# Feed-forward phases with attention products in column tiles of 32, masks ahead of the scores and projections in three fp32r passes

### What does this kernel compute?

```python
def shift_token(t):                       # second half of the features, one token later
    t1, t2 = jnp.split(t, 2, axis=-1)
    t2 = jnp.pad(t2, ((0, 0), (1, 0), (0, 0)))[:, :-1]
    return jnp.concatenate([t1, t2], axis=-1)

def _layer(x, ...):                       # DIM 128, 8 heads of 64, window 64, sequence 256, DEPTH 2
    h = shift_token(x)
    q, k, v = jnp.split(h @ wqkv, 3, axis=-1)            # wqkv 128 x 1536
    q = l2norm(to_heads(q)) * qs
    k = l2norm(to_heads(k)) * ksc
    q, k = rotary_xpos(q, k)
    o = local_attention(q, k, to_heads(v))               # softmax over i - 64 <= j <= i, scores x 8
    x = x + o @ wo
    h = layernorm(shift_token(x)) * lg + lb
    a, g = jnp.split(h @ w1 + b1, 2, axis=-1)            # hidden 341
    return x + (a * gelu(g)) @ w2 + b2

x = L0_attn_x                             # 16 sequences x 256 tokens x 128, fp32
x = x + 0.5 * _L0_ffn_ref(_layernorm(x), ...)            # two of the layers above
x = x + _L0_attn_ref(_layernorm(x), ...)                 # 16 heads, ALiBi
x = x + 0.5 * _L0_ffn_ref(_layernorm(x), ...)
x = x + 0.5 * _L1_ffn_ref(_layernorm(x), ...)            # one of 8 experts per token
x = x + _L1_attn_ref(_layernorm(x), ...)                 # linear attention
x = x + 0.5 * _L1_ffn_ref(_layernorm(x), ...)
```

### What was edited?

- The attention product and its denominators use column tiles of 32: four heads side by side, V in two halves of 32 columns each. The denominators then fill 256 columns of a bank instead of 512, and the rows of `wo` are loaded in the matching order.
- In the bf16 scores all masks are issued ahead of all products; in the transposed scores the offsets and masks of the first two groups are issued ahead of the products of both. The waits for the banks move with them.
- The q, k and v projections use three fp32r matmuls in place of one fp32 matmul (high x high, high x low, low x high). The weights are split once on VectorE, the activations of each item on GpSimd.
- The expert weights are loaded after the second feed-forward phase instead of during it, because their buffer now overlaps others, and VectorE waits for them later.

```diff
-        rec = work[1][:, 4608:5632].rearrange("p (a n) -> p a n", a=2)
+        rec = work[1][:, 4608:5120].rearrange("p (a n) -> p a n", a=2)
...
-        ew = sb("expert_w", [P, NE, EW])
...
+        hh = [sb(f"h_hi{n}", [P, T], F32R) for n in range(2)]
+        hl = [sb(f"h_lo{n}", [P, T], F32R) for n in range(2)]
...
-            fw = sb("ffn_w", [P, DEPTH, FW], F32, ffn_only)
+            fw = sb("ffn_w", [P, DEPTH, FW - 3 * INNER], F32, ffn_only)
+            qw_hi = sb("qkv_w_hi", [P, DEPTH, 3 * INNER], F32R, ffn_only)
+            qw_lo = sb("qkv_w_lo", [P, DEPTH, 3 * INNER], F32R, ffn_only)
...
+        ew = sb("expert_w", [P, NE, EW])
...
-        o1, o2, o3 = 3 * INNER, 3 * INNER + 4 * P, 3 * INNER + 4 * P + 2 * HC * P
+        o1, o2, o3 = 0, 4 * P, 4 * P + 2 * HC * P
...
+        raw_qkv = work[1][:, 6 * INNER:12 * INNER].rearrange("p (l n) -> p l n", l=2)
...
             for l in range(DEPTH):
-                sp.dma_start(fw[:, l, 0:o1], io["wqkv"][l]).then_inc(w_loaded, 16)
+                sp.dma_start(raw_qkv[:, l, :], io["wqkv"][l]).then_inc(w_loaded, 16)
                 r = rest[l]
-                sp.dma_start(r[:, 0:4 * P].rearrange("p (c n) -> p c n", c=4),
-                             io["wo"][l].rearrange("(c p) n -> p c n", p=P)).then_inc(w_loaded, 16)
+                for h in range(HEADS):
+                    g, q = h // 4, h % 4
+                    sp.dma_start(r[32 * q:32 * q + 32, 2 * g * P:(2 * g + 2) * P].rearrange("p (z n) -> p z n", z=2),
+                                 io["wo"][l][h * DH:(h + 1) * DH, :].rearrange("(z p) n -> p z n", z=2)).then_inc(w_loaded, 16)
                 for g in range(2):
                     a = o2 - o1 + g * HC * P
...
-            sp.wait_ge(x_done, SEQS * 2)
+            sp.wait_ge(x_done, SEQS * 3)
...
 
+                def split_h(i):
+                    l, s = layer_of(i)
+                    if l == 0:
+                        pool.wait_ge(f_y0, 2 * (f * SEQS + s + 1))
+                    else:
+                        pool.wait_ge(f_res2, i - SEQS + 1)
+                    free(pool, f_qk, 3 * (i - 1))
+                    pool.tensor_copy(hh[i % 2][:, :], Y[:, s, 0:T]).then_inc(f_h, 1)
+                    pool.wait_ge(f_h, 2 * i + 1)
+                    pool.tensor_tensor(hl[i % 2][:, :], Y[:, s, 0:T], hh[i % 2][:, :].bitcast(F32), ALU.subtract)\
+                        .then_inc(f_h, 1)
...
+                    if k + 1 < ITEMS:
+                        split_h(i + 1)
...
                 def recips(i, a):
                     act.wait_ge(f_den, 2 * i + a + 1)
-                    link(act.activation(rec[:, a, :], PS[:, (3, 0)[a], :], ACT.Ln))
+                    link(act.activation(rec[:, a, :], PS[:, (3, 0)[a], 0:T], ACT.Ln))
                     act.activation(rec[:, a, :], rec[:, a, :], ACT.Exp, scale=-1.0).then_inc(f_rec, 1)
...
+            dve.wait_ge(w_loaded, 16 * N_W * DEPTH)
             for l in range(DEPTH):
                 dve.wait_ge(lbw, l + 1)
                 link(dve.tensor_tensor(b1[:, l, :], b1[:, l, :], R[0][:, l, 0:2 * HC], ALU.add))
+                link(split(qw_hi[:, l, :], qw_lo[:, l, :], raw_qkv[:, l, :]))
                 w1r = rest[l][:, o2 - o1:o3 - o1]
                 last = dve.tensor_scalar(w1r, w1r, lng[:, l:l + 1], None, ALU.mult)
                 if l < DEPTH - 1:
@@ -853,8 +873,8 @@
                 def o_norm(i, a):
                     dve.wait_ge(f_o, 2 * i + a + 1)
                     dve.wait_ge(f_rec, 2 * i + a + 1)
-                    dve.tensor_tensor(OT[:, 2 * a:2 * a + 2, :].rearrange("p c t -> p (c t)"), PS[:, (4, 2)[a], :],
-                                      rec[:, a, :], ALU.mult).then_inc(f_on, 1)
+                    dve.tensor_tensor(OT[:, 2 * a:2 * a + 2, :], PS[:, (4, 2)[a], :].rearrange("p (z t) -> p z t", z=2),
+                                      rec[:, a, :].unsqueeze(1).to_broadcast([P, 2, T]), ALU.mult).then_inc(f_on, 1)
 
                 def cosines(i, t):
...
+                dve.wait_ge(ew_loaded, 16 * N_EW)
                 weights(n * ROWS)
                 for k in range(ROWS + 3):
...
-            dve.wait_ge(ew_loaded, 16 * N_EW)
...
+            def three(out, hi, lo, w_hi, w_lo):
+                pe.matmul(out, hi, w_hi, start=True, stop=False)
+                pe.matmul(out, hi, w_lo, start=False, stop=False)
+                return pe.matmul(out, lo, w_hi, start=False, stop=True)
 
...
                     l, s = layer_of(i)
                     if t == 0:
-                        pe.wait_ge(*((f_y0, 2 * (f * SEQS + s + 1)) if l == 0 else (f_res2, i - SEQS + 1)))
+                        pe.wait_ge(f_h, 2 * i + 2)
                         free(pe, f_p, 3 * i - 3)
                     else:
                         pe.wait_ge(f_cp, 2 * i + 1)
@@ -1278,30 +1303,32 @@
                     for g in range(2):
                         if g == 1:
                             free(pe, *((f_on, 2 * i - 2) if t == 0 else (f_smax, 3 * i - 2)))
-                        last = pe.matmul(PS[:, 1 + t + g, :], Y[:, s, ts_],
-                                         fw[:, l, g * INNER:(g + 1) * INNER], start=True, stop=True)
+                        ws = slice(g * INNER, (g + 1) * INNER)
+                        last = three(PS[:, 1 + t + g, :], hh[i % 2][:, ts_], hl[i % 2][:, ts_], qw_hi[:, l, ws],
+                                     qw_lo[:, l, ws])
                     last.then_inc(f_qk, 1)
 
                 def v_proj(i):
                     l, s = layer_of(i)
                     free(pe, f_smax, 3 * i - 1)
                     for t in range(TILES):
-                        last = pe.matmul(PS[:, 5 + t, :], Y[:, s, t * P:(t + 1) * P], fw[:, l, 2 * INNER:3 * INNER],
-                                         start=True, stop=True)
-                    last.then_inc(f_v, 1)
+                        ts_, ws = slice(t * P, (t + 1) * P), slice(2 * INNER, 3 * INNER)
+                        last = three(PS[:, 5 + t, :], hh[i % 2][:, ts_], hl[i % 2][:, ts_], qw_hi[:, l, ws],
+                                     qw_lo[:, l, ws])
+                    last.then_inc(f_qk, 1)
 
                 def scores(i):
                     pe.wait_ge(f_kb, i + 1)
                     pe.wait_ge(f_qsb, i + 1)
-                    for g in range(3):
-                        bs, hs, w, t, k0, m = (((3, 6), range(8), P, 0, 0, ms0), ((4, 5), range(4), J0W, 1, WIN, ms1),
-                                               ((0, 1), range(4, 8), J0W, 1, WIN, ms1))[g]
+                    pe.wait_ge(f_cp, min(2 * i + 3, 2 * ITEMS * (f + 1)))
+                    groups = (((3, 6), range(8), P, 0, 0, ms0), ((4, 5), range(4), J0W, 1, WIN, ms1),
+                              ((0, 1), range(4, 8), J0W, 1, WIN, ms1))
+                    for bs, hs, w, _, _, m in groups:
                         n = len(hs) // 2
-                        if g == 2:
-                            pe.wait_ge(f_cp, min(2 * i + 3, 2 * ITEMS * (f + 1)))
                         for b in bs:
                             pe.matmul(PS[:, b, 0:n * w], eyeb[:, :], m.unsqueeze(1).to_broadcast([P, n, w]),
                                       start=True, stop=False, skip_group_check=True)
+                    for bs, hs, w, t, k0, _ in groups:
                         for h in hs:
                             r, o = slice(64 * (h % 2), 64 * (h % 2) + 64), (h - hs[0]) // 2 * w
                             last = pe.matmul(PS[:, bs[h % 2], o:o + w], qb[r, h // 2, t * P:(t + 1) * P],
@@ -1318,28 +1345,35 @@
                     last.then_inc(f_mT, 1)
 
                 def scores_T(i):
-                    pe.wait_ge(f_mTs, i + 1)
-                    for n in range(3):
-                        bs, hs, w, j, i0, m = (((2, 3), range(4), J0W, 0, 0, mst0), ((5, 6), range(8), J1W, 1, P, mst1),
-                                               ((0, 1), range(4, 8), J0W, 0, 0, mst0))[n]
+                    groups = (((2, 3), range(4), J0W, 0, 0, mst0), ((5, 6), range(8), J1W, 1, P, mst1),
+                              ((0, 1), range(4, 8), J0W, 0, 0, mst0))
+
+                    def offsets(bs, hs, w, j, i0, m):
                         q = len(hs) // 2
-                        if n == 0:
-                            pe.wait_ge(f_cp, min(2 * i + 4, 2 * ITEMS * (f + 1)))
-                        elif n == 1:
-                            pe.wait_ge(f_vsb, min(i + 2, ITEMS * (f + 1)))
-                        else:
-                            free(pe, f_u, i)
                         for b in bs:
                             for u in range(q):
-                                pe.matmul(PS[:, b, u * w:(u + 1) * w], sel[:, hs[0] + 2 * u + bs.index(b), :], mT[:, i0:i0 + w],
-                                          start=u == 0, stop=False, skip_group_check=True)
+                                pe.matmul(PS[:, b, u * w:(u + 1) * w], sel[:, hs[0] + 2 * u + bs.index(b), :],
```

(68 more changed lines are left out.)

### What does the profiler show before the change?

One profiled execution on the slowest core, in us unless ns is written; L12 is line 12 of the kernel. 1 busy time (PEld: TensorE's weight loads), 2 busy tenths in 40 slices (PEclk: granted clock), 3 DMA queues, 4 the chain that ended last, 5 costly groups with the idle time before them and its releaser, 6 DMA issues.

```text
span 2699.6 us, 47599 instructions
## 1 busy us (share of the span) xinstructions
PE 2413.8 (89%) x19142; PEld 1718.1 (64%) x19142; DVE 1732.0 (64%) x2796; ACT 1523.2 (56%) x2382; POOL 985.6 (37%) x672
## 2 busy tenths in 40 slices
PE   2899999999999869999789999999999995678666
PEld 2567676767676656666456666767667663666366
DVE  3676766777777547777466767677777755443444
ACT  0566666666666516555556666666666653335432
POOL 4554444443534110000054545453444423320342
PEclk8899999999999969999989999999999997889989
DMA  7000000079996000000110000000000000120013
GB/s 141 1 1 1 1 2 1 1 89 124 121 127 67 1 1 1 2 1 2 40 33 1 1 1 1 1 1 1 1 1 1 1 1 27 50 64 1 24 51 97
DMA packets 185181, 73.31 MB, mean 27 GB/s; under 512 B 79434, under 2 KB 180980, under 8 KB 184836
## 3 DMA queue, kind: packets, MB, share of 16 engines
q1 hardware_dynamic: 176948, 56.68, 16.2%
q0 software_dynamic: 5568, 10.12, 1.2%
q10 hardware_dynamic: 2448, 3.48, 0.6%
HBM read 24.05 MB, written 46.18 MB: 26 GB/s over the span
## 4 chain that ended last, share of the span: by engine, by line
PE 78%; DVE 7%; DMA 5%; ACT 5%; issue 2%; POOL 1%; ACTq 1%; SPq 1%; DVEq 0%; POOLq 0%
PE psum L1358 11%; PE psum L1281 8%; PE psum L1387 7%; PE psum L1340 7%; PE psum L1369 4%; PE psum L1289 4%; PE psum L1398 4%; PE psum L1334 3%; PE psum L1303 3%; PE psum L1336 3%; PE psum L1259 2%; DMA y_tokens<-tile_y,tile_x 2%; PE psum L1267 2%; PE psum L1307 2%; PE psum L1497 2%
## 5 line engine op out<-in xcount | busy, mean ns | idle before, releaser
L461 POOL TENSOR_TENSOR work<-work,rot_tables 128x512 f32<-128x512 f32 x256 | 443.3, 1752 | 647.6 <-ACT work L546 647.6
L469 POOL TENSOR_TENSOR work<-work 128x1024 f32<-128x1024 f32 x128 | 301.8, 2357 | 13.0 <-DVE work L864 3.1
L1281 PE MATMUL psum<-ffn_w,y_all 128*128 128x512 f32 x512 | 248.6, 608 | 8.1 <-POOL y_all L476 5.3
L864 DVE TENSOR_TENSOR work<-work,rot_tables 128x1024 f32<-128x1024 f32 x128 | 175.1, 1368 | 108.6 <-ACT work L546 108.6
L1019 DVE TENSOR_REDUCE small<-psum 128x4 f32<-128x1024 f32 x128 | 156.6, 1224 | 92.7 <-PE psum L1507 92.6
L1340 PE MATMUL psum<-work 64*128 64x128 f32 (+1 forms) x2048 | 193.3, 318 | 0.0
L881 DVE TENSOR_TENSOR work<-work,small 128x1024 f32<-128x1024 f32 x128 | 160.7, 1258 | 48.9 <-ACT small L560 47.0
L1387 PE MATMUL psum<-centered,ffn_w 128*128 128x256 f32 x768 | 187.8, 395 | 3.2 <-DVE centered L923 2.9
L657 ACT ACTIVATE work<-psum 128x1024 f32<-128x1024 f32 x128 | 131.0, 1023 | 100.4 <-PE psum L1514 100.4
L1340 PEld LDWEIGHTS psum<-work 64*128 64x128 f32 x2048 | 143.1, 187 | 47.9 <-issue 47.9
L476 POOL TENSOR_TENSOR y_all<-centered,squared 64x256 f32<-64x256 f32 x64 | 49.7, 777 | 333.7 <-ACT squared L606 331.1
(11 more groups left out here) (274 smaller groups left out, 5651.7 us busy)
## 6 DMA issues: line engine op xcount, KB each, us to landing
h_area<-mean_weights SPq DMA_DIRECT2D x16, 2048.0 KB, 24.2
tile_x<-h_area SPq DMA_DIRECT2D x78, 64.5 KB, 1.8
work<-y_tokens SPq DMA_DIRECT2D x8, 512.0 KB, 6.1
stage<-in_consts ACTq DMA_DIRECT2D x1, 3009.0 KB, 12.6
work<-in_x SPq DMA_DIRECT2D x4, 512.0 KB, 28.4
expert_w<-in_ew SPq DMA_DIRECT2D x1, 2048.0 KB, 8.4
expert_w<-in_ew SPq DMA_DIRECT2D x8, 256.0 KB, 6.6
out<-work SPq DMA_DIRECT2D x8, 256.0 KB, 3.5
```

Of the source, the lines that this page charges most:

```text
L461: last = pool.tensor_tensor(b[:, :, :, o_], a[:, :, :, i_], tab[:, l, 1, t, :, o_].unsqueeze(2).to_broadcast([P, 2, HEADS, 32]), ALU.mult)
L469: pool.tensor_tensor(rC[:, t, :], rC[:, t, :], rB[:, t, :], ALU.add).then_inc(f_sum, 1)
L864: dve.tensor_tensor(g(rC[:, t, :]), g(rA[:, t, :]), tab[:, l, 0, t, :, :].unsqueeze(2).to_broadcast([P, 2, HEADS, DH]), ALU.mult)\
L1281: last = pe.matmul(PS[:, 1 + t + g, :], Y[:, s, ts_], fw[:, l, g * INNER:(g + 1) * INNER], start=True, stop=True)
```

### How long did it take before?

| what | before |
|---|---|
| time, median of 3 runs | 2709.12 us (2707.49 to 2718.69) |
| profiled execution's own time | 2701.43 us |
| its span in the trace | 2699.6 us |
| mean granted TensorE clock | 0.96 |
| TensorE matmul busy | 2413.8 us (89%) |
| VectorE busy | 1732.0 us (64%) |
| ScalarE busy | 1523.2 us (56%) |
| GpSimd busy | 985.6 us (37%) |
| TensorE's share of the chain that ended last | 78% |

### What was expected?

The prediction took TensorE to bound the feed-forward phases: 2.4 us saved per item, net 1.8 us after a new wait, x 64 = 115 us; 2709 - 115 + 10 = 2604 us, range 2545 to 2665.

### What happened to the run time?

Change in run time: -4.3%.

| what | before | after |
|---|---|---|
| time, median of 4 runs | 2709.16 us | 2593.13 us (2591.70 to 2596.07) |
| ratio of the times | | 0.9566, 95% interval 0.9542 to 0.9590 |
| span of the profiled execution | 2699.6 us | 2589.9 us |
| first item's maxima transposed at | 91.7 us | 97.3 us |
| from there to the start of the attention phase | 857.0 us | 798.9 us |

The spans differ by 109.7 us: the two stretches that hold the feed-forward phases fall by 58.1 and 62.0 us, 5.6 us are lost at the start and 4.8 us in the expert and last phases. From the transpose of the first item's maxima to that of the last item's, one feed-forward phase takes 766.6 us instead of 825.1 and the other 768.1 instead of 826.3.

What follows compares the result with a forecast made beforehand.

Steps and rivals of the forecast that it cites:

- TensorE bounds the phases, each microsecond per item is 64 us: Both feed-forward phases: one item takes 26.18 us with no TensorE idle time, and there are 64 items.
- Attention product, 0.7 us saved because narrow instructions would be held back: Attention product per item: 4.50 us falls to 3.8, as the 96 shorter instructions may be held back.
- The prediction's 3.2 us: Attention product per item by proportion alone, with the denominators needing half their time, before the allowance for held-back instructions.
- The rival by which each costs 70 ns and the kernel ends slower: Attention product: 96 narrow instructions at 70 ns take 6.7 us, kernel 2789 us; chance of slower by over 0.5% 0.04.
- Projections, 1.0 us saved on TensorE: Six projections per item: three fp32r passes take 0.73 us where one fp32 matmul takes about 0.9.
- GpSimd's split of the activations, priced only at the start of each phase: A GpSimd split at each phase's start, counted within the estimated 10 us of added costs.
- Masks, eight alternations at 0.1 us, put at 0.7: Scores per item: masks ahead drop eight alternations between full-height and half-height tiles, 0.7 us saved.
- A new wait of 0.6 us before the transpose of the maxima: Per item, TensorE gets there about 1.5 us sooner while the chain of copies, cosines and maxima stays as long.
- The slack of 0.87 us: Before the change, VectorE finishes the split of the maxima at 603.95 and TensorE takes it up at 604.82.
- VectorE's chain: Copies, cosines and maxima, starting from the transposes, stay as long and cause an expected new wait of 0.6 us.
- Start, 10 us, expert weights free: Weights' split before the first item, more transfers and GpSimd splits add 10 us; expert weights load while the router works.

### Why was the prediction right in its sum and off in its terms?

The change takes the kernel from 2709 to 2593 us; 2604 was predicted. The main cause is the attention product in column tiles of 32: putting the tiles of 64 back alone gives 2660 us, so they are worth 67 us of the 116. The order of masks and products is worth 29 us in the same way. With one fp32 matmul in place of the three passes the kernel takes 2596 us, 3 us more, which is not clear of noise; the item times show 10 us, about half of it taken back at the start. These add up to about 100 us. The rest comes only with the parts together, since a part put back alone partly fills waits of the others; the traces show this in the first layer, where the longer product with tiles of 64 hides 0.51 us of wait behind it.

That the sum came within 11 us is partly luck. Per item the tiles gave 0.9 to 1.0 us where 0.7 was predicted, and the passes 0.1 to 0.2, where 1.0 less a wait of 0.6 was predicted.

- **"TensorE bounds the phases, each microsecond per item is 64 us" held.** The item fell by 1.94 us in the first layer and 1.86 in the second, 32 of each make 122 us. Between the first and the last item of each phase 58.5 and 58.2 us were measured, as the items at the ends gain less.
- **Attention product, 0.7 us saved because narrow instructions would be held back: mis-sized.** It fell from 4.50 to 3.40 us, 1.10 saved, and 96 instructions in 3.40 us are 35 ns each. Proportion alone gives 3.4 us from the rows of the kernel before: the denominators took 2.2 us, which halve, and the products with V 2.3, which stay. The prediction's 3.2 us for it was a slip. Nothing held the instructions back. The rival by which each costs 70 ns and the kernel ends slower was wrong by a factor of two in that price.
- **Projections, 1.0 us saved on TensorE: the streaming was nearly right, the use of it was not.** Passes of 512 columns follow each other at 0.23 us. The first pass of each of the three groups takes 0.08 to 0.19 us more until the next, which the sum left out; in two of the three the instruction ahead gives it back. But most of the saving falls in the stretch between the transposes of q and k and the transpose of the maxima, where in the second layer other engines set the pace: 9.52 us with three passes, 9.77 with one fp32 matmul. Only 0.22 us of it reached the item. With VectorE's cosines moved out of that stretch it was 9.14 against 9.78, 0.64 us, but that move cost more elsewhere (2750 us in all).
- **GpSimd's split of the activations, priced only at the start of each phase: missed.** In every item of the first layer TensorE waits for it. From the last transposes to the first projection it is 0.86 us instead of 0.44; the split ends 0.05 us before the projection starts. With one fp32 matmul and no split this wait is gone. So in the first layer the stretch behind it was 0.67 us shorter with three passes (9.11 against 9.78), and the item only 0.10. By an estimate from the 0.43 us and 32 items this costs 14 us.
- **Masks, eight alternations at 0.1 us, put at 0.7: about right in sum, wrong in place.** Eight at 0.1 are 0.8, and the old order has twelve stretches of masks or products in the two kinds of scores, the new one six, so six alternations go. The transposed scores fell by 0.31 us, and that counts in full: with the old order alone put back the item grows by 0.31 us in the second layer, 0.39 in the first. The bf16 scores fell by 0.43 us in the first layer and 0.33 in the second, and in the second none of it reaches the end. The alternations are between tiles of 128 and of 64 rows. The Trainium skill, "TensorEngine Tiling (Array Packing)", section "Key Properties", says that changing the tiling mode drains TensorE. The traces agree that each change costs time: two alternations fewer save 0.31 us in the transposed scores and four fewer save 0.43 in the others where nothing waits, 0.11 to 0.16 us each.
- **"A new wait of 0.6 us before the transpose of the maxima": about right in size in the second layer, incomplete in cause.** The slack of 0.87 us is used up and the transpose now follows VectorE's split of the maxima by 0.05 us. The stretch between the transposes of q and k and that of the maxima fell by 0.68 us where the terms that lie in it, 1.0 for the projections and half of the masks' 0.7, come to 1.3. In the first layer it fell by 1.09, and the wait for GpSimd's split of the activations comes on top. The transposes of the maxima themselves take 0.34 us instead of 0.21 where TensorE has to wait for VectorE, 0.13 more in both layers.
- **The prediction named VectorE's chain alone; there are two branches, which end within 0.1 us of each other in the second layer.** One is VectorE's residual, maxima and centering, then the variance, then the v passes. The other is GpSimd's rotation: its 2.4 us addition holds up the 128x16 cast that begins VectorE's split of the maxima. It did so before too (0.49 us for the cast), within the slack. Leaving half the residual out shortened only the first: 2598 us, no gain, and the cast grew from 0.56 to 0.98 us. Halving the addition took away only the second: the cast fell to 0.17 us, but the stretch only to 9.45. With the hold gone the three passes are worth 19 us (2575 against 2593) where they were worth 3; by the item times it is 18 against 10.
- **Start, 10 us, expert weights free: about right.** The first item's maxima are transposed 5.6 us later; the split of the projection weights takes 5.4 us of VectorE ahead of it, and without that split they come 5.3 us earlier. From the expert phase on 4.8 us more are spent; why was not tested.

What stays open: the item times explain 61 of the 67 us of the tiles, 22 of the 29 of the masks and 8 of the 18 that halving the addition gave. The stretch from the last item of the first feed-forward phase to the first of the second, which is mostly the attention phase, took 460.1 us in the changed kernel, 467.3 with the tiles of 64, 464.5 with the old order of masks and 467.9 with half the addition. The longer ones had a lower granted clock, 0.90, 0.92 and 0.89 against 0.93. That adds 7 and 4 us to the first two; whether it belongs to the edits or to the single execution was not tested.

### What carries over to other kernels?

Price a faster instruction in the stretch where it runs: work taken off TensorE between two hand-overs counts only down to the length of the longest chain through the other engines, and if two chains are nearly equal, shortening one shows little or nothing. If a change gives TensorE's input to another engine to prepare, look for that step in every item and not only in the first. Column tiles of 32 paid in full proportion here, and more than the cheaper arithmetic of the projections did. Before an operation is moved on VectorE, look at which GpSimd operation will then run beside it.

### What did the runs show of the hardware?

- Some VectorE operations waited in these traces until a GpSimd operation on SBUF ended, and their record grows to that operation's end. A 128x16 cast took 0.17 us alone, 0.56 and 0.98 with an addition of GpSimd still running, each time ending 0.03 us behind it; a 128x32 operation with a constant took 0.18 us and 1.22, ending 0.04 us behind GpSimd's products. A reduction of 128x1024 took 1.21 us beside the same products and ended 1.2 us ahead of them. The Trainium skill, "SBUF — State Buffer", section "Who interferes with whom", says that VectorE and GpSimd share one pair of ports under an exclusive lock, that copies, casts and operations with a scalar can take it, and that reductions on trn2 never do; the traces agree for the cast, the operation with a constant and the reduction. A trace shows no wait for this, only a longer operation, so it has to be read by the equal ends.
- It goes the other way too. Two products of GpSimd took 3.54 us beside VectorE's cosines, and 2.50 with the cosines moved away.
- After a wait of 2.11 us in a row of otherwise full work TensorE's granted clock was 0.57 over the next 4 us, near the lower of its two levels, and 1.00 again in the stretch behind; masks that follow each other at 0.16 us did so at 0.32.
- Four fp32 column tiles of 32 side by side kept a rate of 35 ns per record: 96 records, two for each of the 48 matmuls, in 3.40 us.
- An fp32r pass of 512 columns costs 0.23 us behind another one, and the first of a group 0.08 to 0.19 us more until the next; behind transposes and behind the fp32 mean the instruction ahead was shorter by 0.08 and 0.19 us.
